# Another order of the attention blocks, and the last two V chunks moved into the attention, in a transformer layer on eight cores

## The edit

The attention goes through blocks 4, 5, 6, 7 first, then 3, 0, 2, 1, then 8 to 15. The K, V and Q stage takes its chunks in the order 0, 4, 1, 5, 2, 6, 3, 7, and the last two of them (rows of chunks 3 and 7) get no V there: their 8 V groups (`vf`, 128 matmuls) stand among the 104 pairs of blocks 4 to 7, with their eviction on ScalarE. The output projection of blocks 4 to 7 stands among the pairs of 3, 0, 2, 1 and the first of 8. The attention's buffers are laid over those of the stages before, so that the transposed rows of the last chunks stay in place. In the feed-forward part the residual store is issued ahead of the background load, and one operand difference (`w_diff`) uses the other buffer and another place in the order.

```diff
-                        if U + 1 in task_at:
-                            bg_load(U + 1)
                         if kind_f[U - 1] == "d":
                             res_store(U - 1)
+                        if U + 1 in task_at:
+                            bg_load(U + 1)
...
-                        elif U == Q1:
+                        elif U == Q1 + 1:
                             v.wait_ge(s_rs[1], 16 * 8)
...
-                        v.tensor_tensor(sum2[U % 2][:].rearrange("p a b c -> p (a b c)"),
+                        v.tensor_tensor(sum2[(U + (U >= Q1)) % 2][:].rearrange("p a b c -> p (a b c)"),
...
                             w_diag(U)
+                            if U == Q1 + 1:
+                                w_diff(U)
...
-                                if U == Q1:
-                                    w_diff(U)
-                                w_diff(U + 1)
+                                if U != Q1:
+                                    w_diff(U + 1)
...
                             if U + 1 < NU and kind_f[U + 1] == "s":
                                 w_rows(U + 1)
+                                w_diff(U + 1)
...
-    order = [3, 0, 2, 1] + list(range(4, NB))
+    order = [4, 5, 6, 7, 3, 0, 2, 1] + list(range(8, NB))
...
+        seq = [0, 4, 1, 5, 2, 6, 3, 7]
         for c in range(8):
             base[c] = len(pieces2)
-            pieces2 += list(range(24 if c < 4 else 8))
-            groups += [("k", c, h) for h in range(4)] + [("v", c, t) for t in range(4)]
-            if c < 4:
+            pieces2 += [k for k in range(24 if c % 2 == 0 else 8) if c < 6 or not 4 <= k < 8]
+            groups += [("k", c, h) for h in range(4)]
+            if c < 6:
+                groups += [("v", c, t) for t in range(4)]
+            if c % 2 == 0:
                 groups += [("q", c, h) for h in range(16)]
...
-    units = [(i, kv) for two in ((3, 0), (2, 1)) for kv in range(NKV) for i in two]
-    units += [(i, kv) for i in range(4, NB) for kv in range(NKV)]
+    units = [(i, kv) for i in range(4, 8) for kv in range(NKV)]
+    units += [(i, kv) for two in ((3, 0), (2, 1)) for kv in range(NKV) for i in two]
+    units += [(i, kv) for i in range(8, NB) for kv in range(NKV)]
+    chunk = [1, 0, 2, 3]
...
+    for k in range(64):
+        fill[5 + k * 22 // 64].append(("vf", 0, k))
+        fill[28 + k * 78 // 64].append(("vf", 1, k))
...
-        lo = max(blk_last[4 * c:4 * c + 4]) + OP_LAG + 3 * (c == 0)
-        hi = blk_last[4 * c + 7] + (TR_LAG if c < 2 else 0)
+        lo = max(blk_last[i] for i in order[4 * c:4 * c + 4]) + OP_LAG + 3 * (c == 1)
+        hi = max(blk_last[i] for i in order[4 * c + 4:4 * c + 8]) + (TR_LAG if c < 2 else 0)
...
+                    e.wait_ge(s_qs[1], 32)
+                    for k in range(4):
+                        e.dma_start(out=ring[k].rearrange("p a b -> p (a b)"), in_=tern[4 + k]
+                                    ).then_inc(s_vw[k], 16)
                     for k in range(4):
                         res_load(k)
-                    for k in range(4, 6):
-                        e.wait_ge(s_ws, 16 * (k + 1))
+                    e.wait_ge(s_ws, 16 * 16)
+                    wo_load(4)
+                    wo_load(5)
+                    e.wait_ge(s_vm, 8)
+                    for k in range(4):
                         wo_load(k)
-                    e.wait_ge(s_ws, 16 * 16)
...
+                        elif kind == "vf":
+                            h, dt = k // 16, k % 16
+                            if (c, h) == (0, 0) and dt % 4 == 0:
+                                t.wait_ge(s_vw[dt // 4], 16)
+                            wt = ring[dt // 4].rearrange("p a b -> p (a b)")
+                            mm = t.matmul(pm[b][:], cqT[c][:, dt, h * 128:(h + 1) * 128],
+                                          wt[:, (dt % 4) * 512:(dt % 4 + 1) * 512],
+                                          start=(dt == 0), stop=(dt == NDT - 1))
...
                         a.activation(pp[n % 4][:], psc[n % 2][:], AF.Exp).then_inc(s_exp, 1)
+                        for kind, c, k in fill[n]:
+                            if kind == "vf" and k % 16 == 15:
+                                b, tl = bank_of[("vf", c, k // 16)], v_tile[4 * c + k // 16]
+                                a.wait_ge(s_vm, 4 * c + k // 16 + 1)
+                                a.activation(vaug[:, tl, :, 0:128],
+                                             pm[b][:].rearrange("p (a b) -> p a b", b=128),
+                                             AF.Identity, scale=stokv[:, tl:tl + 1]
+                                             ).then_inc(s_me[b], 1)
```

More of the change, by code:

```diff
@@ L209, in build_program @@
     keep = ExitStack()
[L210 to L214, removed]
+    XBf = sb("keep", [128, 34816], BF16, keep)[:]
+    XB = XBf[:, 0:28672].rearrange("p (a b c) -> p a b c", b=8, c=512)
+    sum1 = XBf[:, 28672:30720].rearrange("p (a b c) -> p a b c", b=8, c=128)
+    sum2a = XBf[:, 30720:32768].rearrange("p (a b c) -> p a b c", b=8, c=128)
+    xqb = XBf[:, 32768:34816]
     kring = [XBf[:, 2048 * i:2048 * (i + 1)].rearrange("p (a b) -> p a b", b=128)
@@ L363, in _ @@
                     for U in range(4, NU):
+                        if kind_f[U - 1] == "d":
+                            res_store(U - 1)
                         if U + 1 in task_at:
                             bg_load(U + 1)
-                        if kind_f[U - 1] == "d":
-                            res_store(U - 1)
                         if U - 1 in tq_no:
@@ L437, in tail_of @@
                         t.wait_ge(s_i2, quad_no[V])
-                        product(bank(V, "11")[:], sum2[V % 2][:, 1], P5, False, True)
+                        product(bank(V, "11")[:], sum2[(V + (V >= Q1)) % 2][:, 1], P5, False, True)
                         t.wait_ge(s_sd, seed_no[(V, "H")])
-                        product(bank(V, "22")[:], sum2[V % 2][:, 0], P4, False, True)
+                        product(bank(V, "22")[:], sum2[(V + (V >= Q1)) % 2][:, 0], P4, False, True)
                     t.wait_ge(s_const, 16 * 7)
@@ L977, in phase_kvq @@
         for c in range(8):
-            pend += [gidx[("k", c, h)] + 1 for h in range(4)] + [gidx[("v", c, 3)] + 1] * 4
-            if c < 4:
+            pend += [gidx[("k", c, h)] + 1 for h in range(4)]
+            if c < 6:
+                pend += [gidx[("v", c, 3)] + 1] * 4
+            if c % 2 == 0:
                 pend += [gidx[("q", c, h)] + 1 for h in range(16)]
@@ L988, in phase_kvq @@
         for c in range(8):
-            for p in ((4, 10, 16, 22) if c < 4 else ()):
+            for p in (() if c % 2 else (4, 10, 16, 22) if c < 6 else (2, 7, 12, 17)):
                 G = gidx[("k", c, 0)] + p
@@ L1008, in phase_kvq @@
             wob = xqb
-            xqT = [kxqT0, sb("k_xqT1", [128, NDT, 512], BF16, st)[:]]
+            xqT = [kxqT0, kxqT1]
             xqt, csr, dg = kxqt, kcsr, kdg
@@ L1024, in xq_load @@
                             e.wait_ge(s_tr, 2 * (tl - 3))
-                        e.dma_start(out=xqt[tl % 4], in_=xq_scr[tl]).then_inc(s_xq[tl % 4], 16)
+                        e.dma_start(out=xqt[tl % 4], in_=xq_scr[4 * seq[tl // 4] + tl % 4]).then_inc(s_xq[tl % 4], 16)
                     def q_store(c):
                         e.wait_ge(s_ad, rope_no[("q", c, NH - 1)] + 1)
-                        e.dma_start(out=q_scr[4 * c:4 * c + 4].rearrange("b p f -> p b f"),
-                                    in_=qst[c % 2].rearrange("p b h q -> p b (h q)")
-                                    ).then_inc(s_qs[c % 2], 16)
+                        e.dma_start(out=q_scr[2 * c:2 * c + 4].rearrange("b p f -> p b f"),
+                                    in_=qst[c // 2 % 2].rearrange("p b h q -> p b (h q)")
+                                    ).then_inc(s_qs[c // 2 % 2], 16)
                     e.wait_ge(s_bs, 16 * len(tq_no))
@@ L1036, in _ @@
                     for c in range(8):
-                        ng = 24 if c < 4 else 8
+                        ng = (24 if c % 2 == 0 else 8) - (4 if c >= 6 else 0)
                         for k in range(ng):
@@ L1042, in _ @@
                                 e.dma_start(out=ring[n % 6].rearrange("p a b -> p (a b)"),
[L1043 removed]
+                                            in_=tern[pieces2[n]]).then_inc(s_w[n % 6], 16)
                             if c + 1 < 8:
@@ L1047, in _ @@
                                         xq_load(4 * (c + 1) + j)
-                        if 1 <= c <= 4:
+                        if c % 2:
                             q_store(c - 1)
-                        if c == 5:
+                        if c == 6:
                             e.wait_ge(s_qs[0], 32)
+                            e.wait_ge(s_qs[1], 16)
                             for p in range(4):
                                 e.dma_start(out=qb[p], in_=q_scr[order[p]]).then_inc(s_aq[p], 16)
-                        if c == 6:
```

(92 more changed lines are left out.)

10 lines of the change are left out of this document (5 added, 5 removed).

## The computation

```python
xn = layernorm(x)                                    # x: 4 x 4096 x 2048, f32
x + attn(xn, Wq, Wk, Wv, Wo) + ffn(xn, gate_w, up_w, down_w, gate_s, up_s, down_s)

def bitlinear(x, W):                                 # ternary weights, 8-bit activations
    sw = mean(abs(W)) + 1e-5;  Wq = clip(round(W / sw), -1, 1) * sw
    sx = 127 / clip(max(abs(x), -1), 1e-5);  xq = clip(round(x * sx), -128, 127) / sx
    return xq @ Wq.T
def attn(x, Wq, Wk, Wv, Wo):                         # 16 heads of 128, 4 KV heads
    q, k, v = rope(bitlinear(x, Wq)), rope(bitlinear(x, Wk)), bitlinear(x, Wv)
    p = softmax(where(causal, -inf, q @ k.T / sqrt(128)))
    return bitlinear(p @ v, Wo)
def ffn(x, gate_w, up_w, down_w, gate_s, up_s, down_s):   # inner size 5632
    return ((silu((x @ gate_w.T) * gate_s) * ((x @ up_w.T) * up_s)) @ down_w.T) * down_s
```

## Baseline

| | before |
|---|---|
| median of 3 runs | 3026.9 us (3023.88 to 3030.09) |
| the profiled execution's own time | 3025.09 us |
| its span (slowest core; the others 3010.6 and up) | 3023.5 us |
| PE busy | 2906.8 us, 96% |
| DVE busy | 1562.7 us, 52% |
| ACT busy | 1127.0 us, 37% |
| POOL busy | 442.3 us, 15% |
| first and last exponential of the attention start at | 2226.9 and 2938.4 us |

### Its profile

The page is one execution under the profiler, slowest core; times in us unless marked ns, Lnnn a source line. Parts: engine busy times, 40 slices in busy tenths (PEclk is TensorE's granted clock), DMA queues, the critical chain, the costliest instruction groups (busy, mean ns, idle before and its releaser), DMA issues. The chain is left out here.

```text
span 3023.5 us, 48453 instructions; the slowest of 8 cores (3010.6 to 3023.5 us)
## 1 busy us (share of the span) xinstructions
PE 2906.8 (96%) x17014; PEld 1484.5 (49%) x17348; DVE 1562.7 (52%) x2232; ACT 1127.0 (37%) x1228; POOL 442.3 (15%) x508
## 2 busy tenths in 40 slices
PE   5999999999999999999999999999988999999997
PEld 3444444444444444444444444444445566666663
DVE  6677665545436666665434355556347434332321
ACT  4222223233122323322222211222346668788870
POOL 0000011000001011010000023333110221111114
PEclk9999999999999999999999999999999999999999
DMA  7888887688878777876899666779721554433338
GB/s 171 168 174 174 179 157 150 146 188 175 189 173 187 164 151 166 182 166 150 181 210 220 158 226 233 264 256 330 251 95 50 147 130 116 106 95 82 82 78 242
DMA packets 138137, 510.97 MB, mean 169 GB/s; under 512 B 15664, under 2 KB 16048, under 8 KB 122544
## 3 DMA queue, kind: packets, MB, share of 16 engines
q0 software_dynamic: 49392, 158.88, 33.9%
q1 hardware_dynamic: 82176, 317.52, 31.8%
q10 hardware_dynamic: 6336, 31.46, 3.1%
HBM read 566.52 MB, written 79.69 MB: 214 GB/s over the span
## 5 line engine op out<-in xcount | busy, mean ns | idle before, releaser
L1460 ACT ACTIVATE a_pp<-a_psc 128x1024 bf16<-128x1024 f32 x544 | 554.7, 1024 | 157.8 <-PE a_psc L1432 133.7
L494 PE MATMUL f_pb<-hdnT,f_raw 128*128 128x512 bf16 x2756 | 607.1, 379 | 3.2
L494 PEld LDWEIGHTS f_pb<-hdnT,f_raw 128*128 128x128 bf16 x2816 | 274.9, 98 | 328.5
L1411 PEld LDWEIGHTS a_pv<-vaug,a_pp 128*128 128x128 bf16 x4352 | 293.2, 99 | 157.8 <-issue 49.1
L1411 PE MATMUL a_pv<-vaug,a_pp 128*128 128x129 bf16 x4352 | 343.9, 222 | 21.7 <-DVE a_pp L1563 11.5
L421 PE MATMUL f_pb<-xnB,f_sum 128*128 128x512 bf16 x1345 | 321.5, 379 | 1.6
L1432 PE MATMUL a_psc<-qw,kT 128*128 128x512 bf16 x974 | 304.5, 385 | 9.9 <-ACT a_pp L1460 2.4
L421 PE MATMUL f_pb<-xnB,f_raw 128*128 128x512 bf16 x1333 | 305.6, 379 | 1.4
L554 ACT ACTIVATE f_arena<-f_pb,c_gs 128x512 bf16<-128x512 f32 x133 | 90.8, 686 | 468.6 <-PE f_pb L421 448.4
L321 POOL DMA_DIRECT2D f_raw<-gu_w x174 | 107.6, 619 | 952.7 <-PE f_pb L421 844.0
L421 PEld LDWEIGHTS f_pb<-xnB,f_sum 128*128 128x128 bf16 x1376 | 134.6, 98 | 162.4
(11 more groups left out here) (135 smaller groups left out, 3162.8 us busy)
## 6 DMA issues: line engine op xcount, KB each, us to landing
f_raw<-gu_w POOLq DMA_DIRECT2D x174, 512.0 KB, 8.8
f_xw<-at_w SPq DMA_DIRECT2D x64, 1024.0 KB, 11.9
xnB<-tern SPq DMA_DIRECT2D x128, 512.0 KB, 8.6
f_xw<-x_perm SPq DMA_DIRECT2D x32, 1024.0 KB, 7.7
f_raw<-dn_w POOLq DMA_DIRECT2D x64, 512.0 KB, 9.7
qw<-tern SPq DMA_DIRECT2D x44, 512.0 KB, 3.9
xq_scr<-f_xqb SPq DMA_DIRECT2D x32, 512.0 KB, 10.3
k_wof<-at_w ACTq DMA_DIRECT2D x16, 1024.0 KB, 10.6
```

Of the source, the lines that this page charges most:

```text
L494: mm = t.matmul(bank(U, tc)[:], wt[:, it, :], hdnT[:, j * 16 + it, tc * 512:(tc + 1) * 512], start=(j == 0 and it == 0), stop=(j == 2 and ...
L1411: mm = t.matmul(pv[hb][:, o:o + DH + 1], pp[n % 4][:, half * 512 + g * 128: half * 512 + (g + 1) * 128], vaug[:, tile, kv, 0:DH + 1], star ...
L1460: a.activation(pp[n % 4][:], psc[n % 2][:], AF.Exp).then_inc(s_exp, 1)
```

## A guess before measuring

TensorE bounds the kernel nearly everywhere except the targeted stretch; holes filled 37 us, plus 4 for the seed, less 10, 6 and 4, gives 21 us, so 3006 us; predicted 3007 us, range 2994 to 3020.

## On the chip

Run time stayed within half a per cent, down by 0.32%.

The changed kernel takes 0.9968 of the time before (95% interval 0.9954 to 0.9982), some 10 us less: undisturbed executions took 3017.53 to 3021.05 us, those of the kernel before 3023.6 to 3031.0 us and one 3035.9. Executions in which the granted clock of a whole die was low (five of ten of the changed kernel) are left out of the ratio. The profiled execution took 3021.05 us, its slowest core (core 0) 3019.4 us.

The account below looks back on a forecast made before the run.

Parts of the forecast that it names:

- The short blocks with nothing beside them lose about 29 us: Blocks 3, 0, 2, 1, bare from 2225 to 2300 us: 21.6 us PE idle plus some 7 us for lower clock.
- The projection starts 14 pairs late, so some 10 us of that stay: Short blocks: projection starts only 14 pairs after block 7, leaving 14 of 40 pairs bare; some 10 us given back.
- VectorE among its unit chains delays the projection's evictions by 6 us: Short blocks: VectorE, busy 20.43 of 25 us, also evicts the projection among its unit chains; 6 us of waits given back.
- slower: Short blocks: seven projection matmuls per pair outrun DMAs and two PSUM banks, 40 us stall, clock falls; 3045 us, chance 0.04.
- Blocks 4 to 7 give 8 us with V beside them: From 2300 to 2500 us PE idles 8 us above the next hundred's pace; V matmuls among 104 pairs fill it.
- V weights arrive late: 4 us: Attention's start: V weights load only after the last Q store but are needed at the fifth pair; 4 us given back.
- A seed's wait in the feed-forward part brings 4 us: Feed-forward part: 5.7 us seed wait mostly goes through earlier residual store and a difference no longer waiting; 4 us gained.

## Afterwards

### Why the prediction was half right

The measured outcome: the kernel became faster by 0.32% (3017.5 to 3021.0 us against 3023.6 to 3031.0 and one 3035.9), some 10 us, half of the 21 us forecast. The gain comes with the new orders of the blocks and the chunks and not with the moved V groups. With all V groups back in the projections and the rest of the change kept, the kernel took 0.9971 of the time before; with the whole change 0.9968. In the profile with V back, the attention, in which the output projection of blocks 4 to 7 now stands beside the short blocks 3, 0, 2, 1, took 706.7 us in place of 710.1, and the K, V and Q stage took at most 477.4 us on any core in place of 482.5. How the total divides between the two orders is not shown: with the old order of the chunks as well, the kernel took 0.997, but with an interval from 0.9934 to 1.0006.

The forecast was too high above all because of the 40 pairs of the short blocks. They lost 29.6 us of TensorE (time beyond their matmuls at full pace: waits and lower clock) and were to lose 16 with the projection beside them; they still lose 23.7.

- *The short blocks with nothing beside them lose about 29 us.* Right: 29.6 by matmul counts.
- *The projection starts 14 pairs late, so some 10 us of that stay.* Right: these pairs lose 9.5. With 32 V matmuls moved there the 14 pairs took 24.5 us in place of 24.3, with 6.9 us more work in them.
- *VectorE among its unit chains delays the projection's evictions by 6 us.* This is the step that failed, in size: the other 26 pairs lose 14.5 us, 12.8 of them in the last 13. Of it TensorE waits 8.9 us, in four waits, for evictions of the projection, and 2.1 us for the mask and the copies (core 0). The mechanism has a second half that the forecast only touched under "slower": when a transpose or a scale matmul takes the other of the two PSUM banks while a projection group is under way, the schedule gives the next projection group the bank that the last one has just filled. TensorE must then wait until VectorE, with copies, a product, a reduction, a quantisation and a mask queued ahead, comes to that eviction; four groups in a row met this, at up to 3.3 us each. With the bank chosen by the last projection group the 13 pairs took 40.5 us in place of 46.7, the attention 11.9 us less, and the whole kernel 0.993 of the time before. On the kernel before the same rule took 7.8 us off the attention, so the change had met an old weakness and made it some 4 us dearer. The DMAs, which the forecast named beside the banks as the way to slower, ended none of TensorE's waits in these pairs. The Trainium skill, page "Perfetto Trace Analysis", section "Optimizing Tensor Performance", says that independent matmul groups should rotate through different PSUM banks, so that the eviction of one overlaps the matmuls of the next; this case's trace agrees, and the schedule did rotate, but over all uses and not over the groups. The Trainium skill, page "PSUM — Partial Sum Buffer", section "Engine vs sequencer instructions", calls the queue of VectorE a strict FIFO; this case's trace agrees, as the eviction ran last of nine operations in 6 us, one behind the other.
- *Blocks 4 to 7 give 8 us with V beside them.* Near by the number, wrong on the whole: their loss went from 18.1 to 11.9 us, 6.2 less, but it was not the kernel's gain. With nothing beside them these 104 pairs take 114.1 us, 1.10 each, since the exponential of 1.02 us limits most of them; V's 27.6 us cost 20.4 on top. Of the 7.2 us so saved, 3.9 went to the hand-over from the projections to the attention (with the way to the first exponential), 0.4 to the short pairs, and 1.4 to a projection stage that shrank by 26.2 us, not 27.6. Moving V brought nothing measurable.
- *V weights arrive late: 4 us.* No such wait is seen; the hand-over, which the forecast had at nothing, cost as much in another way, so that this term fits by luck. The stage now ended in K groups, whose rotation on VectorE and addition on GpSimd must end before the attention starts: 5.1 us from the last projection matmul to the first score, in place of 1.6, and the clock at its lower level for up to 10 us right behind. With one V group put back at the end it was 1.7 us again.
- *A seed's wait in the feed-forward part brings 4 us.* It fell away (3.2 to 5.7 us on the eight cores), but 2.1 to 4.1 us of waits for a sum of operand rows on VectorE, and on most cores up to 1.9 us for weights from DMA, came in its place: 1.2 us were left, and even they are within the spread of this part between profiles of the same code (1737.1 to 1739.4 us; 1738.8 before).
- Not forecast: the pairs behind the short blocks lose 1.9 us more than before.

The sum by measured terms: 5.9 + 6.2 + 1.2 - 3.9 - 1.9 = 7.5 us for the median core, less 0.2 for the projection stage. The kernel's time goes by the slowest core, and there some 3 us more came from that stage: four cores had needed 479.6 to 482.5 us before, against 473.7 to 474.0 on the others; with interleaved chunks and all V in the stage they were at most 477.4, and with the old chunk order 479.1 to 482.8 on four cores again. That the last 3 us of the total are this is argued from those durations, not shown by a time: the run with the old chunk order had too wide an interval.

One thing makes single profiles a poor measure of the total. From the last exponential to the end of the kernel, where the last output projection stands alone, the cores took 84.7 to 97.0 us over all the profiles, whatever the kernel. On core 0 of the changed kernel it was 94.2 us, and VectorE's evictions waited 41.3 us there for stores of output tiles to land; on core 2 87.1 us and 33.7. So the last exponential of the slowest core starts 11.9 us earlier than before (2926.5 in place of 2938.4 us), while the two profiled executions differ by 4.0 us.

### What to carry to other kernels

Before filler is moved, work out for both places what limits the pairs there when bare; beside pairs that ScalarE holds at 1.10 us with 0.89 us of matmuls (two at 0.2153, eight at 0.057), little is free, while pairs held up by VectorE's chains have room but evict late. When small uses share two PSUM banks with long groups, choose the bank of a long group by the last long group. And let a stage end in the work whose results need the shortest chain behind the matmul.

### What the runs showed of the hardware

TensorE, busy without a break from 2176.8 to 2190.8 us, idled 4.8 us at the hand-over (changed kernel, core 0) and was at 1.2 GHz from 2193.5 to 2203.7 us, though it had work again from 2195.6 on (clock 0.53 over that window, and 6.75 us of 11 busy). The first 28 pairs lost 3.6 us, nearly all in the first five. After a wait of 1.3 us in the same place, with one V group at the end, and another 2.5 us behind the first scores, the lower level lasted at most 6.8 us. Behind the 3.3 us wait among the short pairs the clock was at 1.2 GHz again from 2398.3 to 2401.7 us (0.57 over 2398 to 2402), and seven projection matmuls took 2.15 us in place of 1.67.
